# Reordering around the second cross attention and the last feed-forwards of a two-layer gated transformer kernel

**Profiler page.** The page is one execution under the profiler, slowest core; times in us unless marked ns, Lnnn a source line. Parts: engine busy times, 40 slices in busy tenths (PEclk is TensorE's granted clock), DMA queues, the critical chain, the costliest instruction groups (busy, mean ns, idle before and its releaser), DMA issues.

```text
span 391.5 us, 6859 instructions
## 1 busy us (share of the span) xinstructions
PE 327.2 (84%) x2134; PEld 232.9 (59%) x2134; DVE 288.1 (74%) x740; ACT 269.5 (69%) x953; POOL 121.9 (31%) x227
## 2 busy tenths in 40 slices
PE   4889998636478879898998899988957999987796
PEld 4868987413225545565655555765644788764556
DVE  0777779578869976898989989646585987945515
ACT  2478897656447997989989899516217888754060
POOL 1327574147413231332323333211112533421200
PEclk9999999966579998999999999999996999999999
DMA  6800000000039799105941984000000000000001
GB/s 215 339 3 1 2 3 0 0 1 3 0 71 214 149 202 199 28 2 120 210 102 39 211 183 163 2 2 0 2 1 0 3 2 0 3 0 0 2 0 54
DMA packets 6907, 24.74 MB, mean 63 GB/s; under 512 B 1451, under 2 KB 1528, under 8 KB 6136
## 3 DMA queue, kind: packets, MB, share of 16 engines
q1 hardware_dynamic: 6872, 24.31, 25.8%
HBM read 7.00 MB, written 0.52 MB: 19 GB/s over the span
## 4 chain that ended last, share of the span: by engine, by line
PE 46%; DVE 21%; ACT 17%; DMA 5%; issue 5%; SPq 3%; POOL 1%; DVEq 0%; ACTq 0%
PE ps L444 8%; ACT pring L1224 7%; PE ps L541 7%; PE ps L561 7%; PE ps L618 5%; PE ps L601 5%; DVE nm L1621 4%; PE ps L470 3%; SPq L863 3%; PE ps L724 3%; ACT arena L1100 3%; DVE xn L1302 3%; DMA stack<-sides 3%; PE ps L688 2%; ACT arena L1208 2%
## 5 line engine op out<-in xcount | busy, mean ns | idle before, releaser
L1621 DVE TENSOR_REDUCE nm<-ps 128x1 f32<-128x512 f32 x128 | 81.4, 680 | 16.0 <-PE ps L688 15.9
L1224 ACT ACTIVATE pring<-ps,nm 128x512 f32<-128x512 f32 x128 | 88.7, 721 | 4.3 <-DVE nm L1621 4.2
L1100 ACT ACTIVATE arena<-ps,nmx 128x77 f32<-128x77 f32 x256 | 79.1, 342 | 15.3 <-DVE nmx L1393 15.0
L988 POOL TENSOR_SCALAR_AFFINE_SELECT pring<-pring 128x128 f32<-128x128 f32 x128 | 37.1, 293 | 82.8 <-ACT pring L1224 82.8
L688 PE MATMUL ps<-stack 128*128 128x512 f32 x128 | 54.8, 490 | 6.7 <-DMA stack<-hid 3.4
L1100 ACT ACTIVATION_READ_ACCUMULATOR arena<-ps,nmx 128x1 f32 x256 | 57.1, 223 | 0.0
L953 POOL TENSOR_TENSOR arena<-arena,rden 128x616 f32<-128x616 f32 x32 | 39.2, 1224 | 52.9 <-DVE rden L1402 52.9
L444 PE MATMUL ps<-ident,pring 128*128 128x128 f32 x320 | 47.1, 277 | 7.2 <-ACT arena L1208 5.6
L444 PEld LDWEIGHTS ps<-ident,pring 128*128 128x128 f32 x320 | 37.0, 141 | 21.1 <-POOL pring L988 9.8
L561 PEld LDWEIGHTS ps<-arena 128*128 128x128 f32 x320 | 38.9, 191 | 13.2 <-DVE arena L1409 11.8
L944 POOL TENSOR_TENSOR rstd<-var,minus_half 128x4 f32<-128x4 f32 x18 | 18.4, 1022 | 89.5 <-DVE var L1295 89.5
(11 more groups left out here) (146 smaller groups left out, 517.6 us busy)
## 6 DMA issues: line engine op xcount, KB each, us to landing
stack<-sides SPq DMA_DIRECT2D x32, 256.0 KB, 4.9
stack<-arena SPq DMA_DIRECT2D x16, 256.0 KB, 5.0
stack<-hid SPq DMA_DIRECT2D x12, 256.0 KB, 5.1
wa_sb<-in_wa SPq DMA_DIRECT2D x1, 1536.0 KB, 13.6
early<-in_w SPq DMA_DIRECT2D x2, 512.0 KB, 7.2
stack<-hid SPq DMA_DIRECT2D x8, 128.0 KB, 2.5
arena<-in_wa SPq DMA_DIRECT2D x1, 1024.0 KB, 4.8
pring<-in_wf SPq DMA_DIRECT2D x1, 768.0 KB, 9.7
```

The lines of the kernel that those rows point to most:

```text
L988: pool.affine_select(out=blk, in_=blk, compare_op=ALU.is_gt, fill=0.0, base=0, pattern=[[1, P]], channel_multiplier=-1).then_inc(masked, 1)
L1100: ins = act.activation(Pc[:, i % PC_SLOTS, h * HS:h * HS + M], bank(where[key])[:, h % 4 * HS:h % 4 * HS + M], ACT.Exp, bias=nmx[:, i % 4, ...
L1224: release(act.activation(pring[:, n % 2, i, :], bank(f"S{i}"), ACT.Exp, bias=nm1[:, n % 8, i:i + 1], accum_out=den1[:, n % 8, i:i + 1]), ( ...
L1621: dve.tensor_reduce(nm1[:, n % 8, i:i + 1], bank(f"S{i}"), AX.X, ALU.max, negate=True).then_inc(nm1_ready, 1)
```

**Old kernel.**

- median of 3 runs: 395.18 us (394.85 to 398.5)
- profiled execution: 393.52 us, span 391.5 us
- PE busy: 327.2 us (84%)
- DVE busy: 288.1 us (74%)
- ACT busy: 269.5 us (69%)
- POOL busy: 121.9 us (31%)
- chain that ended last: PE 46%, DVE 21%, ACT 17%, DMA 5%, issue 5%
- mean granted TensorE clock: 0.952

**Task.**

```python
x = x + tanh(g_xattn[0]) * L0_xattn(layernorm(x), ctx)       # 16 heads of 64
x = x + tanh(g_ffn[0]) * L0_ffn(layernorm(x))                # ternary weights, 8-bit activations
x = x + tanh(g_xattn[1]) * L1_xattn(layernorm(x), ctx)
x = x + tanh(g_ffn[1]) * L1_ffn(layernorm(x))

def mha(x, y, ..., causal):                                  # 16 heads of 32
    xn, yn = ln(x, lnx), ln(y, lny)
    a = softmax(q(xn) @ k(yn).T * D ** -0.5)
    if causal: a = a * mask
    x_out = x + (a @ v(yn)) @ li1_w + li1_b
    return x_out + gelu(ln(x_out, ln3) @ li2_w + li2_b) @ li3_w + li3_b

def L1_xattn(xx, ee):
    x = ln(xx, ln1)
    x = x + mha(x, x, a1, causal=True)
    x = ln(x, ln2)
    return x + mha(x, ee, a2, causal=False)

def L1_ffn(x):                                               # one expert of eight
    probs = softmax(x @ Wr.T)
    return (gelu(x @ W1[7] + b1[7]) @ W2[7] + b2[7]) * probs[:, 7:8]
```

**Change tried.**

1. Before a2's cross attention, VectorE does ln2's gain for batch 0 ahead of the copies of the second fold, its bias between them and the statistics of a2's norm ahead of the last of them; every other one of these copies is ScalarE's now. The add of batch 1's a1f output comes behind the normalisation.
2. In a1, ScalarE's two copies of batch 1's normalised tiles, which followed one another behind head 5, are made inside head 5 and inside head 6.
3. The score matmuls of both cross attentions leave out the three pad columns of each head, in the matmul's moving operand and in its output.
4. The last two feed-forwards alternate: the down matmuls of one batch stand between the up matmuls of the two, in two halves around the transposes of the next norm; a2's residual is added for each batch by itself.

```diff
--- before.py
+++ after.py
@@ -332,7 +332,7 @@
         for f_site in CROSS:
             for n_use in range(2 * n_fold[f_site]):
                 kv, n_part = divmod(n_use, n_fold[f_site])
-                eng = "act" if f_site == "l0" and kv == 0 and n_part % 2 else "dve"
+                eng = "act" if n_part % 2 and (f_site, kv) in (("l0", 0), ("a2", 1)) else "dve"
                 count = sum(c[0] == eng for c in fold_copies.values()) + 1
                 fold_copies[f_site, kv, n_part] = (
                     eng, {"dve": fold_dve, "act": fold_act}[eng], count)
@@ -538,8 +538,10 @@
                             claim(pe, res, ("sc", site, i, q),
                                   read_by=(exp_done, s * NU + i + 1) if q else None)
                             c0 = (half * 8 + q * 4) * HS
-                            m = pe.matmul(bank(res)[:, 0:4 * HS], xnT[:, b, t * P:(t + 1) * P],
-                                          FK[:, b, c0:c0 + 4 * HS], start=True, stop=True)
+                            m = pe.matmul(bank(res)[:, 0:4 * HS].rearrange("p (h s) -> p h s", s=HS)[:, :, 0:M],
+                                          xnT[:, b, t * P:(t + 1) * P],
+                                          FK[:, b, c0:c0 + 4 * HS].rearrange("p (h s) -> p h s", s=HS)[:, :, 0:M],
+                                          start=True, stop=True)
                             filled(m, ("sc", site, i, q))
                     if site == "l0" and i == 1:
 
@@ -591,21 +593,22 @@
                         claim(pe, "B", "wsum")
                         filled(pe.matmul(bank("B")[:, 0:3], ones[:, :], wsum[:, :], start=True, stop=True), "wsum")
 
-            def ffn(site, b):
+            def ffn_up(site, b, parts=range(NF)):
                 w1, w2, _ = FFN_W[site]
                 pe.wait_ge(xnT_ready, nthT(site, b))
-                for k in range(NF):
+                for k in parts:
                     res = f"S{k}"
                     claim(pe, res, ("up", site, b, k),
                           read_by=(gelu_done, FFNS.index(site) * NB + b + 1) if k == NF - 1 else None)
                     filled(pe.matmul(bank(res), w1[:, k * P:(k + 1) * P], xnT[:, b, :], start=True, stop=True),
                            ("up", site, b, k))
-                if site == "f1":
-                    claim(pe, "T0", ("logits", b), read_by=(logits_ready, b + 1))
-                    for t in range(NT):
-                        m = pe.matmul(bank("T0")[:, t * 8:(t + 1) * 8], xnT[:, b, t * P:(t + 1) * P],
-                                      wf1_sb[:, 2 * HID:2 * HID + 8], start=True, stop=True)
-                    filled(m, ("logits", b))
+
+            def logits(b):
+                claim(pe, "T0", ("logits", b), read_by=(logits_ready, b + 1))
+                for t in range(NT):
+                    m = pe.matmul(bank("T0")[:, t * 8:(t + 1) * 8], xnT[:, b, t * P:(t + 1) * P],
+                                  wf1_sb[:, 2 * HID:2 * HID + 8], start=True, stop=True)
+                filled(m, ("logits", b))
 
             def ffn_down(site, b, tiles=range(NT)):
                 w2 = FFN_W[site][1]
@@ -814,10 +817,10 @@
                         ffn_down("a1f", b, tiles_with_pair[n])
                 return pair_issued
 
-            ffn("a1f", 0)
+            ffn_up("a1f", 0)
             ln_transposes("a1f", 1)
             fold("a2", 0, down_beside_fold(0))
-            ffn("a1f", 1)
+            ffn_up("a1f", 1)
             fold("a2", 1, down_beside_fold(1))
             for n in range(len(VO_GROUPS)):
                 transpose_values("a2", 0, n, VO_BANKS["a2"][n])
@@ -825,19 +828,23 @@
 
             ln_transposes("a2", 0)
             cross("a2")
-            ffn("a2f", 0)
+            ffn_up("a2f", 0)
             ln_transposes("a2f", 1)
-            ffn("a2f", 1)
             ffn_down("a2f", 0)
-            ffn_down("a2f", 1)
-
-
+            ffn_up("a2f", 1)
+
+
+            ffn_down("a2f", 1, range(0, 2))
+            ln_transposes("f1", 0)
+            ffn_down("a2f", 1, range(2, NT))
             pe.wait_ge(loaded["wf1"], 16)
-            ln_transposes("f1", 0)
-            ffn("f1", 0)
+            ffn_up("f1", 0)
+            logits(0)
+            ffn_down("f1", 0, range(0, 2))
             ln_transposes("f1", 1)
-            ffn("f1", 1)
-            ffn_down("f1", 0)
+            ffn_down("f1", 0, range(2, NT))
+            ffn_up("f1", 1)
+            logits(1)
             ffn_down("f1", 1)
 
 
@@ -1116,11 +1123,11 @@
                     if site == "a2" and i == NU:
                         ln_evac("a2f", 0, ("a2_ln3_g", "a2_ln3_b"))
 
-            def gelu(site, b, names=None):
+            def gelu(site, b):
                 for k in range(NF):
-                    if k == 2 and b == 0:
-
-                        ln_evac(site, 1, names)
+                    if site == "a1f" and k == 2 and b == 0:
+
+                        ln_evac("a1f", 1, ("a1_ln3_g", "a1_ln3_b"))
                     key = ("up", site, b, k)
                     res = await_bank(act, key)
                     release(act.activation(hid[:, b, k, :], bank(res), ACT.Gelu, bias=col(FFN_W[site][2], k)), key)
@@ -1194,9 +1201,11 @@
                 res = await_bank(act, key)
                 release(act.activation(V[:, t, :], bank(res), ACT.Copy), key)
 
-            def a1_evac(b):
-                ln_evac("a1", b, ("a1_lnx_g", "a1_lnx_b"), last=False)
-                ln_evac("a1", b, ("a1_lny_g", "a1_lny_b"), dst=ynT)
+            def a1_evac(b, parts="qk"):
+                if "q" in parts:
+                    ln_evac("a1", b, ("a1_lnx_g", "a1_lnx_b"), last=False)
+                if "k" in parts:
+                    ln_evac("a1", b, ("a1_lny_g", "a1_lny_b"), dst=ynT)
 
             def pt_copy(n, piece):
                 key = ("p1", n, piece)
@@ -1229,30 +1238,31 @@
                     if u == 0:
                         for m, _ in next_projections(n - 1):
                             high_half(m)
+                    if u == 0 and n in (5, 6):
+                        a1_evac(1, "qk"[n - 5])
                 if n == 0:
                     copy_values(2)
                 if n >= HG and n % HG == 1:
                     sums_across(n // HG - 1)
-                if n == 5:
-                    a1_evac(1)
 
             project_context("a2", 1)
             ln_evac("a1f", 0, ("a1_ln3_g", "a1_ln3_b"))
             project_context("a2", 0)
             preload(ACT.Gelu)
-            gelu("a1f", 0, ("a1_ln3_g", "a1_ln3_b"))
+            gelu("a1f", 0)
             gelu("a1f", 1)
+            fold("a2", 1)
             copy_transposed_values("a2", 0)
             ln_evac("a2", 0, ("a2_lnx_g", "a2_lnx_b"))
             preload(ACT.Exp)
             cross("a2")
-            for site, names in (("a2f", ("a2_ln3_g", "a2_ln3_b")), ("f1", None)):
-                if site == "a2f":
-                    preload(ACT.Gelu)
-                else:
-                    ln_evac(site, 0, names)
-                gelu(site, 0, names)
-                gelu(site, 1)
+            preload(ACT.Gelu)
+            gelu("a2f", 0)
+            ln_evac("a2f", 1, ("a2_ln3_g", "a2_ln3_b"))
+            gelu("a2f", 1)
+            for b in range(NB):
+                ln_evac("f1", b)
+                gelu("f1", b)
             preload(ACT.Exp)
             for b in range(NB):
                 act.wait_ge(logits_ready, b + 1)
@@ -1329,12 +1339,12 @@
                 ins.then_inc(xn_ready, 1)
                 dve.wait_ge(xn_ready, nth("ln1", b))
 
-            def ln2_gain(b, tiles):
+            def ln2_gain(b, tiles=range(NT)):
                 for t in tiles:
                     did(dve.scalar_tensor_tensor(x1[:, b, t, :], xo[:, b, t, :], mv[:, b, t, 0:1], row("ln2_g"),
                                                  ALU.subtract, ALU.mult))
 
-            def ln2_bias(b, tiles):
+            def ln2_bias(b, tiles=range(NT)):
                 settle()
                 dve.wait_ge(rstd_ready, nth("ln2", b))
                 for t in tiles:
@@ -1458,14 +1468,16 @@
                 read_out(dve.tensor_tensor(xo[:, b, :, :], src, xb[:, b, :, :], ALU.add), key)
                 settle()
 
-            def ln_both(site, before, src):
-
-                before(0)
-                ln_stats(site, 0, src)
-                before(1)
-                ln_norm(site, 0, src)
-                ln_stats(site, 1, src)
-                ln_norm(site, 1, src)
+            def a2_residual(b, step):
+
+                if step == 0:
+                    did(dve.tensor_tensor(xb[:, b, :, :], x1[:, b, :, :], row4("a2_li3_b"), ALU.add))
+                elif step == 1:
+                    did(dve.tensor_tensor(xb[:, b, :, :], xb[:, b, :, :], xo[:, b, :, :], ALU.add))
+                else:
+                    did(dve.scalar_tensor_tensor(r[:, b, :, :], xb[:, b, :, :], tg[:, 1:2], r[:, b, :, :],
+                                                 ALU.mult, ALU.add))
+                settle()
 
```

(33 more changed lines are left out.)

**Outcome.** The edit saved 1.5% of the run time.

The changed kernel takes 389.51 us (median, 388.56 to 390.08) against 395.12 us before (394.85 to 398.5, one more run than above). The ratio is 0.9846 (95% interval 0.9808 to 0.9883), 5.6 us less. The profiled execution took 389.63 us, its span is 387.9 us.

What follows compares the result with a forecast made beforehand. VectorE was taken to bound the kernel at the entry to the second cross attention, with the transposes of values binding after the change. Terms 4.2 + 0.7 + 0.2 + 0.6 = 5.7 us gave 389.5 us, between 386.5 and 392.8.

Steps and rivals of the forecast that it cites:

- the right successor: Entry to second cross attention: ten transposes of values, ending at 288.67 us, bind once normalised tiles are done about 288.1.
- 0.6 us and not 3.6: Last feed-forwards: alternating fills TensorE's waits, but softmax, residual and output passes still end about 388.5 instead of 389.1 us.
- the last logits still end near 380.7, as before: Last feed-forwards: half of the 7.2 us of down matmuls behind the last logits moves ahead, so their end stays.
- 18 of 32 units: Cross attention loops: score matmuls without pad columns save 0.04 us per unit, on the chain there, 0.7 us in all.
- the strongest way to slower: Cross attention scores: gapped operand makes each instruction take half again its 0.27 us, costing 9.7 us: 401 us; slower 0.04.
- this 0.2 us of gain: a1: splitting batch 1's copies over two heads takes away no work, but gains 0.2 us.
- a chain through transfers: a1, at batch 1's copies: the chain runs through transfers; the term for the split is 0.2 us.
- The large term: Entry to second cross attention: scores start at 290.3 to 290.4 us, 4.2 us saved, and all that follows shifts.
- three small terms: Pad columns 0.7 us, batch 1's split copies 0.2 us, last feed-forwards 0.6 us, all as gains.

Runs made afterwards that it cites:

- the norm part alone: Kernel before, plus ln2's gain, bias and a2's statistics placed among a2's second-fold copies, every other copy on ScalarE: 389.86 us against 394.59, ratio 0.9880.

**Why the prediction was right in the sum, and which of its terms were not.**

**The main cause.** Of the 5.6 us, 4.16 come from one place: the second cross attention starts that much earlier, because VectorE no longer does ln2's gain and bias and the statistics and normalisation of a2 one behind another after its last fold copy. From the second fold's first matmul to the first scores it took 13.43 us before and 9.27 us after, and everything behind is shifted. With this part alone the kernel took 0.9880 of the time before (0.9841 to 0.9919), the whole change 0.9846. The prediction had 4.2 us and named the right successor: the ten transposes of values that stand ahead in TensorE's list bind now, and the transposes of xn start behind them without a wait. Putting the copies back on VectorE, in the new order, cost only 0.61 us of this (9.88 us): the order alone brings 3.55 us, and sharing the copies adds little to it, since VectorE makes the last two (0.86 us together) almost wholly inside the 1.01 us in which GpSimd computes the reciprocal deviation for it.

**The last feed-forwards.** The prediction said that alternating would bring 0.6 us and not 3.6, since the last logits would end no earlier, and from there softmax and VectorE's passes would set the end. The mechanism was right and the size off: the stretch from the last attention output to the end fell from 39.04 to 37.72 us, by 1.32 (37.71 to 37.73 in all five kernels that have this part and the gate). Of that, 0.77 us are the wait between the two output passes and a slightly shorter second one, as predicted. The term that was mis-sized is "the last logits still end near 380.7, as before": counted from the add of the attention output they end 0.55 us earlier. The chains that ended last show where. Between TensorE's groups stood 4.34 us of other engines' steps before, from the first transposes to the last logits, and 0.76 us after. The down matmuls there, put in their place, went from 7.16 to 11.24 us. These two alone would be a loss of 0.5 us. But the groups themselves got shorter, by 1.04 us in all: the eight up matmuls of a feed-forward take 3.70 us when TensorE comes out of a wait and 3.44 to 3.45 when they stand behind other matmuls, the four transposes 0.63 to 0.64 in the first case and 0.44 to 0.51 in the second.

```profile
376.17 3.70 PE ps L601 x8
```

is the last group of up matmuls on the chain before. The last one after, with what follows it, reads

```profile
373.59 3.45 PE ps L603 x8
...
377.06 0.69 ACT hid L1133
377.77 1.28 ACT L1035
```

So a wait of TensorE costs more here than its idle time: the chain counts a group from the end of the one ahead, and without one ahead it is about 0.25 us longer. The Trainium skill, page "TensorE: Matmul & The Clock Gate", section "Step-by-step: what each phase is for", says that the drain of one matmul overlaps the fill of the next, and that a single isolated one can't hide its drain; the trace agrees, with these 0.25 us for each group of up matmuls.

The same lines say where the chain that sets the end begins: with the last Gelu rather than with the logits. In ScalarE's list Exp's table is loaded (1.28 us, L1035) behind the last Gelu. The Trainium skill, page "ScalarE: Activation LUTs", section "What ACT_TABLE_LOAD costs", gives about 1283 ns for the load, which agrees, and a drain of about 1380 ns with it; here ScalarE's first exponential of the gate starts 1.43 us after the end of the last Gelu, so no such drain is seen on this chain. With the gate left out (no table load, no softmax, no addition of b2) the same stretch took 35.07 us, 2.65 less, and TensorE's last down matmul set the start of the last pass: so much does the chain behind the last Gelu hold back of what alternating frees on TensorE.

**The pad columns.** The prediction took 18 of 32 units as paced by TensorE and 0.04 us for each, 0.7 us in all. The matmuls do get 0.04 us shorter per unit, but the stretches with the two loops got shorter by 0.24 and 0.15 us, and with the pads put back into the changed kernel longer by 0.24 and 0.31: 0.4 to 0.55 us. The step that failed is "on the chain in some 18 of 32 units", the reading that TensorE paces every unit whose chain runs through TensorE alone. In the units without extra work the period was 2.76 us with 320 columns and with 308. What gates them is in the rows of TensorE's weight loads (PEld), in the changed kernel:

```profile
51.90 0.71 PE L444 MATMUL ps<-ident,arena 128*128 128x128 f32 x5
52.50 0.89 DVE L1419 COPY arena<-ps 128x384 f32<-128x384 f32 x2 [0.57 <-PE ps L444]
53.44 1.19 PEld L563 LDWEIGHTS ps<-arena 128*128 128x128 f32 x10 [0.28 <-DVE arena L1419]
```

and with the pads put back into it:

```profile
53.57 1.19 PEld L561 LDWEIGHTS ps<-arena 128*128 128x128 f32 x10 [0.26 <-DVE arena L1417]
```

TensorE transposes the probabilities, VectorE copies them (0.89 us), and only then can TensorE load them as weights for the product with the values, behind which the next transposes stand. The score matmuls run beside VectorE's copies and are done in time, with 1.04 us or with 1.08. This ring takes the same time, 2.75 us, where neither score matmuls nor exponentials are left, at the end of the loop in the kernel before:

```profile
345.86 1.19 PEld L561 LDWEIGHTS ps<-arena 128*128 128x128 f32 x10 [0.63 <-DVE arena L1409]
...
348.61 1.19 PEld L561 LDWEIGHTS ps<-arena 128*128 128x128 f32 x10 [1.07 <-DVE arena L1409]
```

So it is not ScalarE that sets this period either: its sixteen instructions for a unit take 2.57 us, and then it waits up to 0.20 us for VectorE's maxima:

```profile
54.59 0.33 ACT L1107 ACTIVATE arena<-ps,nmx 128x77 f32<-128x77 f32 x1 [0.20 <-DVE nmx L1403]
```

No run shortened VectorE's copies, so that a shorter copy would shorten the period is read from the traces and not tested. The columns bring their 0.04 us only in units in which TensorE has more to do and the copies are ready ahead of it, as one in which the period fell from 3.18 to 3.14 us. The gapped operand, the strongest way to slower, did no harm: a score matmul takes a median of 422 ns instead of 433; the 11 ns are about 12/320 of the 0.27 us from one to the next.

**Batch 1's copies in two heads.** The prediction gave this 0.2 us of gain. It costs 0.46 us in the traces: heads 4 to 7 take 19.35 to 19.37 us in the four kernels with the split and 18.89 to 18.91 us in three of the four without, all at a mean granted clock of 0.91; the fourth without it, at the full clock, took 17.25 us. With the split taken out of the changed kernel, TensorE's next query projection started 9.11 instead of 9.61 us after the preceding reciprocal of sums. With the split it waited 1.09 us: not for its own operand, xnT, which was copied in time, but for its output bank, which holds the tiles that both copies read and which the second copy, ynT, now frees one head later. The prediction looked at the total work of ScalarE and at a chain through transfers, not at who takes the bank next.

**The sum.** -4.16 - 1.32 - 0.39 + 0.46 = -5.41 us in the traces, -5.61 by the medians, against -5.7 predicted, with misses in three small terms: 0.7 too little at the end, against 0.3 and 0.66 too much for the columns and the split. The large term was right by its mechanism; that the small ones, one of them with the wrong sign, cancel to 0.3 us is luck.

**What to carry to other kernels.**

Where an engine has a chain of small steps behind a row of copies that another engine paces, look for the idle time between the copies: the steps fit there, and ordering alone brought 3.55 of 4.16 us. When work is moved ahead of a point, ask what reads the last result next and whether other engines' lists stand in the same order; a copy made in two portions freed its source bank later and delayed the next user of that bank by half a microsecond. A chain that names one engine for a loop does not show that a shorter instruction there shortens the period: look at what its weight loads wait for, and whether the period is the same where that instruction is missing.

**What the runs showed of the hardware.**

In these traces TensorE's granted clock fell after short waits, and not the same way in each execution of the same code. These stretches of before (us, busy time and instructions of PE, PEld, DVE, ACT and POOL, granted clock, DMA share, GB/s) hold the start of the second cross attention:

```profile
288.70:292.70 4.00, 0.00 (x0) 0.00 (x1) 3.23 (x16) 0.72 (x2) 1.01 (x1) 1.00 0.00 0
292.70:294.50 1.80, 0.70 (x5) 0.45 (x5) 1.33 (x9) 1.02 (x2) 0.32 (x1) 0.63 0.02 5
294.50:297.00 2.50, 2.50 (x5) 1.72 (x6) 0.00 (x0) 1.24 (x2) 0.69 (x1) 0.50 0.00 0
```

and these the same work after:

```profile
292.30:294.60 2.30, 2.26 (x8) 1.43 (x8) 0.91 (x3) 1.29 (x2) 1.01 (x1) 1.00 0.00 0
...
296.00:298.90 2.90, 1.60 (x5) 0.66 (x5) 1.68 (x4) 2.90 (x21) 1.22 (x1) 0.93 0.00 0
298.90:301.00 2.10, 2.10 (x8) 1.75 (x9) 2.00 (x5) 2.10 (x15) 1.05 (x1) 0.50 0.03 8
```

Before, the clock fell to the lower of its two levels (1.2 instead of 2.4 GHz) behind the 4 us wait, and the first eight score matmuls took 4.61 us. After, the wait is 1.22 us and they take 2.32 us at the full clock. But the clock falls then as well, some 6 us behind the start of these matmuls, behind the waits of the loop's start (1.35, 0.44 and 0.84 us): the next five transposes take 1.30 us where later ones take 0.71, and four score matmuls 2.17 instead of 1.20. The faster first scores brought no shorter loop: it takes 55.54 us with the norm part alone and 55.55 before, and 55.40 in the changed kernel, which has no pad columns.

The same instructions differ between executions by more than most parts of this change. In heads 4 to 7 of a1, where ScalarE's two copies for batch 1 were not split, TensorE waited 1.9 us for ScalarE in four kernels. In three of them the clock fell behind it (mean granted clock of the stretch 0.91), in the fourth it stayed full (1.00), and there these heads took 17.25 instead of 18.9 us. At head 0 the first score matmuls waited for a transfer for 1.85 to 3.15 us. In the two traces with waits of 3.00 and 3.15 us, one of them the changed kernel's, they ran at the lower clock, and the stretch from the gate matmuls to the first reciprocal of sums took 64.98 and 64.91 us instead of 63.37 to 63.92. With a start that was 0.48 us later this is why the two profiled spans differ by 3.6 us only while the medians differ by 5.6. The Trainium skill, page "TensorE: Matmul & The Clock Gate", section "What's actually happening", says that the number of matmuls at the lower clock varies from run to run of one kernel; these traces agree for the same stretch of code in different kernels (0.91 in three, 1.00 in one).
